# Two graph layers on one core: a rebuilt prologue, 13 of 16 groups of scores on TensorE, and statistics on ScalarE

**Profile.** The page is one execution under the profiler, slowest core; times in us unless marked ns, Lnnn a source line. Parts: engine busy times, 40 slices in busy tenths (PEclk is TensorE's granted clock), DMA queues, the critical chain, the costliest instruction groups (busy, mean ns, idle before and its releaser), DMA issues.

```text
span 1256.7 us, 33636 instructions
## 1 busy us (share of the span) xinstructions
PE 1220.4 (97%) x14879; PEld 971.6 (77%) x14879; DVE 925.8 (74%) x1273; ACT 123.3 (10%) x324; POOL 148.6 (12%) x273
## 2 busy tenths in 40 slices
PE   5899989999999999999999999999999999999997
PEld 5799989989988988888888888887788544444443
DVE  7899998798798779778967797678777553563322
ACT  6580010010001000000100010000100100000000
POOL 3213111111111111121111111100000000000000
PEclk9999999999999999999999999999999999999999
DMA  9999999999999999999999997831100663953402
GB/s 184 114 179 166 176 174 175 169 192 174 167 180 159 147 147 169 148 134 155 143 135 126 141 108 87 75 46 35 36 35 2 211 258 98 367 220 135 171 30 69
DMA packets 105847, 177.06 MB, mean 141 GB/s; under 512 B 8592, under 2 KB 41552, under 8 KB 105696
## 3 DMA queue, kind: packets, MB, share of 16 engines
q0 software_dynamic: 38944, 75.06, 55.8%
q1 hardware_dynamic: 39504, 79.74, 18.5%
q10 hardware_dynamic: 27248, 20.06, 5.2%
HBM read 326.31 MB, written 49.84 MB: 299 GB/s over the span
## 4 chain that ended last, share of the span: by engine, by line
PE 76%; DVE 2%; issue 0%; ACT 0%; DVEq 0%
PE fp_bank L1474 19%; PE fp_bank L1446 15%; PE fp_bank L1419 14%; PE fp_bank L1417 13%; PE fp_bank L1421 13%; DVE fp_seen L1131 1%; PE fp_bank L1464 1%; PE fp_bank L1500 1%; PE fp_bank L1456 0%; DVE fp_both L1111 0%; DVE fp_xin L1153 0%; DVE fp_xin L1158 0%; DVE fp_ef L1381 0%; ACT fp_values L931 0%; DVE fp_ef L1386 0%
## 5 line engine op out<-in xcount | busy, mean ns | idle before, releaser
L1111 DVE SCALAR_TENSOR_TENSOR fp_both<-fp_rise,fp_pair,fp_a 128x1024 f32<-128x1024 f32 x511 | 630.4, 1280 | 157.1 <-issue 155.7
L1417 PE MATMUL fp_bank<-fp_ef,fp_both 128*128 128x129 f16 x4096 | 716.8, 219 | 11.1 <-DVE fp_both L1111 8.2
L1419 PE MATMUL fp_bank<-fp_ef,fp_both 128*128 128x129 f16 x4096 | 717.3, 223 | 0.0
L1421 PE MATMUL fp_bank<-fp_ef,fp_both 128*128 128x129 f16 x4096 | 716.6, 218 | 0.0
L1417 PEld LDWEIGHTS fp_bank<-fp_ef,fp_both 128*128 128x128 f16 x4096 | 396.7, 97 | 26.4 <-issue 12.9
L1419 PEld LDWEIGHTS fp_bank<-fp_ef,fp_both 128*128 128x128 f16 x4096 | 399.2, 97 | 13.1
L1421 PEld LDWEIGHTS fp_bank<-fp_ef,fp_both 128*128 128x128 f16 x4096 | 407.9, 100 | 0.0
L1045 POOL DMA_DIRECT2D fp_a<-in_adjG x256 | 135.4, 532 | 665.4 <-DMA fp_a<-in_adjG 351.4
L1446 PE MATMUL fp_bank<-fp_a,fp_values 128*128 128x512 fp8e4 x896 | 211.6, 379 | 0.0
L1474 PE MATMUL fp_bank<-fp_a,fp_values 128*128 128x512 fp8e4 x832 | 184.5, 381 | 0.0
L1474 PEld LDWEIGHTS fp_bank<-fp_a,fp_values 128*128 128x128 f16 x832 | 81.6, 98 | 95.0 <-issue 1.1
(11 more groups left out here) (117 smaller groups left out, 390.1 us busy)
## 6 DMA issues: line engine op xcount, KB each, us to landing
fp_a<-in_adjG POOLq DMA_DIRECT2D x256, 256.0 KB, 36.2
a_scratch<-fp_a SPq DMA_DIRECT2D x144, 256.0 KB, 26.2
fp_a<-a_scratch SPq DMA_DIRECT2D x52, 512.0 KB, 6.0
fp_both<-a_scratch SPq DMA_DIRECT2D x20, 512.0 KB, 6.4
fp_values<-in_x SPq DMA_DIRECT2D x8, 512.0 KB, 7.9
fp_xin<-in_x ACTq DMA_DIRECT2D x8, 512.0 KB, 27.2
x_scratch<-fp_xin ACTq DMA_DIRECT2D x8, 512.0 KB, 27.0
fp_ef<-x_scratch POOLq DMA_DIRECT2D x2, 2048.0 KB, 18.8
```

The source lines that it names most:

```text
L1111: nc.vector.scalar_tensor_tensor(out=both[:, n % MASKS, jj, :, :].rearrange("p w k -> p (w k)").bitcast(F32), in0=rise[:, i % 2, :], scala ...
L1417: nc.tensor.matmul(acc(i, t), hi, ef[:, j, 0, :], start=fresh, stop=False, skip_group_check=True)
L1419: nc.tensor.matmul(acc(i, t), hi, ef[:, j, 1, :], start=False, stop=False, skip_group_check=True)
L1421: last = nc.tensor.matmul(acc(i, t), lo, ef[:, j, 0, :], start=False, stop=False, skip_group_check=True)
```

**Timings so far.**

| | before |
|---|---|
| median of 3 runs | 1257.61 us (1256.44 to 1258.38) |
| profiled execution: time, span | 1258.44 us, 1256.7 us |
| TensorE busy | 1220.4 us (97%) |
| VectorE busy | 925.8 us (74%) |
| ScalarE busy | 123.3 us (10%) |
| GpSimd busy | 148.6 us (12%) |
| chain that ended last | PE 76%, DVE 2% |

**Reference program.**

```python
# x: (8192, 128) f32; adj: (8192, 8192) int32 of 0 and 1, about 0.1% ones; a: (256, 1); w1: (128, 128)
h = relu(layernorm(x))
e = leaky_relu(h @ a[:128] + (h @ a[128:]).T, 0.01)
x = x + softmax(where(adj > 0, e, -9e15), axis=1) @ h
h = relu(layernorm(x))
x = x + (adj == 1) @ (h @ w1) + (adj == 2) @ (h @ w2) + (adj == 3) @ (h @ w3) + bias
```

**Modification.**

- The identity that the transposes need is made by VectorE out of 33 small fills and 4 subtractions, no longer by GpSimd.
- TensorE runs 24 dense products ahead of its first transposes, three behind each group of scores, and three instead of four behind the last.
- TensorE takes 13 of 16 groups of scores (not 5, 10 and 15). ScalarE centres all 16 groups and copies each transposed group three groups later (before two); it centred 14 before.
- The first piece of x is split in two; GpSimd's loads of the adjacency wait until the sixth piece has landed.
- Reciprocals of the source weights (`weights_back`) and the least score (`least_score`) move from ahead of unit 0 to behind units 1 and 3; the products that use the reciprocals come one unit later.
- In each block `measure` moves from VectorE to ScalarE as 16 activations with sums and one of the negated means; VectorE turns the sum of squares into a variance at position 9 (10 in block 1), `shifts` stays at 10 (11 in block 1). The last block's measure stays on VectorE.

```diff
--- before.py
+++ after.py
@@ -35,14 +35,15 @@
 H = NB // 2
 KC = LC // CH
 NLC = NT // LC
-BY_DVE = (3, 6, 9, 14, 15)
+BY_DVE = (5, 10, 15)
 BY_PE = [k for k in range(NCH) if k not in BY_DVE]
 NPE = len(BY_PE)
 PARTS = [slice(0, 2), slice(2, 4), slice(4, LC)] + [slice(g * LC, (g + 1) * LC) for g in range(1, NLC)]
-PE_RUNS = [(0, 2), (4, 5), (7, 8), (10, 12), (13, 13)]
-NEASED = 14
-DVE_ORDER = [("stats", 0), ("stats", 1), ("stats", 2), ("stats", 3), ("dot", 3), ("stats", 4), ("stats", 5), ("dot", 6),
-             ("stats", 6), ("dot", 9), ("stats", 7)]
+PE_RUNS = [(0, 4), (6, 9), (11, 13), (14, 14)]
+PIECES = [(0, 4), (4, 8)] + [(c * LC, (c + 1) * LC) for c in range(1, NLC)]
+DVE_ORDER = [("stats", 0), ("stats", 1), ("stats", 2), ("stats", 3), ("stats", 4), ("stats", 5), ("stats", 6), ("dot", 5),
+             ("stats", 7), ("stats", 8), ("dot", 10)]
+COPY_LAG = 3
 EPS = 1e-5
 SLOPE = 0.01
 SPREAD = 8.0
...
@@ -61,7 +62,8 @@
 PART_AT = 28
 MASKS = 3
 PART = 3
-BUSY = (4, 1, 6, 2)
+BUSY = (3, 1, 6, 2)
+EARLY, BETWEEN = 24, 3
 LOW = -3.0e38
 
 F32 = mybir.dt.float32
...
@@ -844,8 +848,8 @@
         with nc.Block() as block:
             @block.sync
             def _(sp):
-                for c in range(NLC):
-                    sp.dma_start(h[:, span(c), 0:D], tiles[:, span(c), :]).then_inc(loaded[c], 16)
+                for c, (first, last) in enumerate(PIECES):
+                    sp.dma_start(h[:, first:last, 0:D], tiles[:, first:last, :]).then_inc(loaded[c], 16)
                 for n in range(NU):
                     i, pos, p = UNITS[n]
                     if n == 0:
...
@@ -902,6 +906,18 @@
                         nc.scalar.activation(part[:, half, :], near(half), ACT.Identity, bias=bcol[:, 0:1],
                                              scale=unscale[:, 0:1]).then_inc(part_out, 1)
 
+                def measure(i):
+                    act.sem_inc(act_step, 1)
+                    for t in range(TB):
+                        nc.scalar.activation(tmp[:, t, :], xin[:, t, :], ACT.Copy, accum_out=total[:, t:t + 1]
+                                             ).then_inc(added, 1)
+                    act.wait_ge(added, (i + 1) * TB)
+                    nc.scalar.activation(away1[:, :], total[:, :], ACT.Copy, scale=-1.0 / D).then_inc(centred, 1)
+                    act.wait_ge(centred, i + 1)
+                    for t in range(TB):
+                        nc.scalar.activation(tmp[:, t, :], xin[:, t, :], ACT.Square, bias=away1[:, t:t + 1],
+                                             accum_out=square[:, t:t + 1]).then_inc(squared, 1)
+
                 def root(i):
                     act.wait_ge(biased, i + 1)
                     nc.scalar.activation(std[:, :], var[:, :], ACT.Sqrt).then_inc(rooted, 1)
...
@@ -972,20 +988,22 @@
                         act.wait_ge(scored, m - 1)
                     nc.scalar.activation(hT[:, m % 2, :], bank[:, m % 2, :], ACT.Copy).then_inc(hT_ready0, 1)
 
-                act.dma_start(rise[:, 1, 0:2 * D], a_rows.partition_broadcast(P)).then_inc(across_in, 16)
                 act.wait_ge(warmed, 1)
                 nc.scalar.activation(warm[:, :], warm[:, :], ACT.Sqrt).then_inc(warmed, 1)
-                for k in range(NEASED):
-                    act.wait_ge(centred0, k // KC + 1)
+                for k in range(NCH):
+                    act.wait_ge(centred0, next(c for c, (first, last) in enumerate(PIECES) if k * CH < last) + 1)
                     for t in range(k * CH, (k + 1) * CH):
                         nc.scalar.activation(h[:, t, 0:D], h[:, t, 0:D], ACT.Relu, bias=away[:, t:t + 1]
                                              ).then_inc(eased, 1)
-                    if k >= 2 and k - 2 in BY_PE:
-                        transfer(k - 2)
-                transfer(NEASED - 2)
+                    if k == 1:
+                        act.dma_start(rise[:, 1, 0:2 * D], a_rows.partition_broadcast(P)).then_inc(across_in, 16)
+                    if k - COPY_LAG in BY_PE:
+                        transfer(k - COPY_LAG)
                 act.wait_ge(biased0, 1)
                 nc.scalar.activation(std0[:, :], var0[:, :], ACT.Sqrt).then_inc(rooted0, 1)
-                transfer(NEASED - 1)
+                for k in range(NCH - COPY_LAG, NCH):
+                    if k in BY_PE:
+                        transfer(k)
                 act.wait_ge(warmed, 2)
                 nc.scalar.activation(warm[:, :], warm[:, :], ACT.Exp).then_inc(warmed, 1)
                 act.wait_ge(bounded, 1)
...
@@ -1010,6 +1028,9 @@
                     if i + 1 < NB:
                         rise_for(i + 1)
                     keep_rows(i - 1)
+                    if i > 1:
+                        act.wait_ge(turned, (i - 1) * 2)
+                    measure(i - 1)
                     root(i - 1)
                     norm(i - 1)
                     fetch(i)
...
@@ -1047,14 +1068,11 @@
                                    ).then_inc(adj_in[n % FLIGHT], 16)
 
                 pool.dma_start(aw[:, :], a2).then_inc(a_in, 16)
-                nc.gpsimd.memset(ident[:, :], 0.0).then_inc(made, 1)
-                pool.wait_ge(made, 1)
-                nc.gpsimd.affine_select(out=ident[:, :], in_=ident[:, :], compare_op=ALU.not_equal, fill=1.0,
-                                        base=0, pattern=[[-1, P]], channel_multiplier=1).then_inc(made, 1)
                 nc.gpsimd.memset(ones[:, :], 1.0).then_inc(wide_one, 1)
                 nc.gpsimd.memset(seen[:, :], 0).then_inc(unseen, 1)
                 pool.dma_start(wt[:, :], w1).then_inc(w_in, 16)
                 pool.dma_start(bcol[:, :], bias.unsqueeze(1)).then_inc(b_in, 16)
+                pool.wait_ge(loaded[5], 16)
                 for n in range(KEPT):
                     load(n)
                 pool.wait_ge(ended, 5)
...
@@ -1158,22 +1176,27 @@
                         nc.vector.scalar_tensor_tensor(out=xin[:, t, :], in0=acc(i, t)[:, 0:D], scalar=inv[:, t:t + 1],
                                                        in1=xin[:, t, :], op0=ALU.mult, op1=ALU.add).then_inc(fin, 1)
 
-                def measure(i):
+                def measure_last():
                     for t in range(TB):
-                        dve.wait_ge(fin, i * FIN + TB + t + 1)
+                        dve.wait_ge(fin, (NB - 1) * FIN + TB + t + 1)
                         nc.vector.bn_stats(out=stats[:, t, :], in_=xin[:, t, :]).then_inc(counted, 1)
                     for t in range(TB):
-                        dve.wait_ge(counted, i * TB + t + 1)
+                        dve.wait_ge(counted, t + 1)
                         nc.vector.bn_aggr(out=mv[:, t, :], in_=stats[:, t, :]).then_inc(averaged, 1)
-                    dve.wait_ge(averaged, (i + 1) * TB)
+                    dve.wait_ge(averaged, TB)
                     nc.vector.tensor_scalar(var[:, :], mv[:, :, 1], EPS, None, ALU.add).then_inc(biased, 1)
+                    nc.vector.tensor_scalar(away1[:, :], mv[:, :, 0], -1.0, None, ALU.mult).then_inc(averaged, 1)
+                    dve.wait_ge(averaged, TB + 1)
+
+                def spreads(i):
+                    dve.wait_ge(squared, (i + 1) * TB)
+                    nc.vector.tensor_scalar(var[:, :], square[:, :], 1.0 / D, EPS, ALU.mult, ALU.add).then_inc(biased, 1)
 
                 def shifts(i):
                     dve.wait_ge(rooted, i + 1)
                     nc.vector.reciprocal(rstd[:, :], std[:, :]).then_inc(inverted, 1)
                     dve.wait_ge(inverted, i + 1)
-                    nc.vector.scalar_tensor_tensor(out=shift[:, :], in0=mv[:, :, 0], scalar=-1.0, in1=rstd[:, :],
-                                                   op0=ALU.mult, op1=ALU.mult).then_inc(shifted, 1)
+                    nc.vector.tensor_tensor(shift[:, :], away1[:, :], rstd[:, :], ALU.mult).then_inc(shifted, 1)
 
                 def tails(i):
                     for k in range(2):
...
@@ -1190,9 +1213,19 @@
                     nc.vector.tensor_scalar(wneg[:, :], wt[:, :], -1.0, None, ALU.mult).then_inc(ended, 1)
                     dve.wait_ge(ended, 2)
                     nc.vector.reduce_max(ends[:, 1:2], wneg[:, :], AX).then_inc(ended, 1)
+
+                def least_score():
                     nc.vector.tensor_scalar(nh2[:, :], h2c, -1.0, None, ALU.mult).then_inc(ended, 1)
                     dve.wait_ge(ended, 4)
                     nc.vector.reduce_max(ends[:, 2:3], nh2[:, :], AX).then_inc(ended, 1)
+
+                def weights_back():
+                    nc.vector.reciprocal(back[:, :], src[:, :]).then_inc(backed, 1)
+                    dve.wait_ge(backed, 1)
+                    nc.vector.tensor_copy(backs[:, :, 0], back[:, :]).then_inc(backed, 1)
+                    dve.wait_ge(backed, 2)
+                    nc.vector.tensor_tensor(backs[:, :, 1], back[:, :], backs[:, :, 0],
+                                            ALU.subtract).then_inc(backed, 1)
 
                 def weight_scale():
```

(87 more changed lines are left out.)

**Estimate beforehand.** The prediction took TensorE to bound the kernel after the prologue. Gains of 3.7 + 0.5 + 0.6 - 0.6 + 2 = 6.2 us gave 1251.4 us, between 1247 and 1257.

**Effect.** The edit cost 0.86% of the run time.

The changed kernel took 1269.55 us (median of 4, 1268.78 to 1271.19) against 1257.34 us before (median of 4, 1256.44 to 1258.38), 12.2 us more. The ratio on record is 1.0086, with a 95% interval of 1.0049 to 1.0123. It is slower by about 0.9%.

A forecast was written before the change was run, and what follows sets the result against it.

The forecast's parts named there:

- the cost of a group: Prologue, TensorE's groups of scores: 2.42 us halved to 1.2 us, plus 0.9 us of three dense products, about 2.1 us.
- the time ahead of the first weighted product moves the end one for one: Whole kernel: TensorE bounds it after the prologue, so moving the first weighted product moves the end nearly one for one.
- The earlier start of centring: Prologue, ScalarE: the half-size first piece lets centring begin near 7.5 us, where it began at 9.67 us before.
- ScalarE would set the pace with the clock up: Prologue: ScalarE's 16 centrings of 1.2 us and 13 copies of 0.60 us, 27 us, set the pace.
- The 3.7 us of earlier taking: End of the prologue: taking the scores starts some 3.7 us earlier than the 40.24 us before.
- the shorter chain from taking to that product: Up to the first mask: perhaps 0.5 us from the clock, 0.6 us from reciprocals and least score leaving the path.
- The moved statistics and reciprocals: Block starts: statistics moved to ScalarE save perhaps 2 us of waits; reciprocals give perhaps 0.6 us back in the first block.
- the 7.9 us: From 56 us to the end: the sum of TensorE's waits for VectorE, taken as the only listed ones.
- The way to end slower that the prediction named: Prologue: clock stays at or falls to 1.2 GHz, 13 groups cost 3.8 us each, about 1275 us; slower: chance 0.10.

**Why the prediction was wrong.**

The forecast was 1251.4 us, 6.2 us faster; the kernel took 1269.55 us, 12 us slower.

The main cause: TensorE's clock fell from 2.4 to 1.2 GHz near 13.5 us, after 2.08 us in which TensorE had no work, and stayed there until 61 us. The three dense products meant to hold it up then cost twice as much and brought nothing. A group of scores (four transposes on TensorE, their copy by ScalarE, eight small products) took 3.65 us of TensorE, where it takes 1.91 us with the clock up and 2.45 us at the low clock without dense products. Filling the 2.08 us with twelve unread dense products brought the kernel to 1248.1 us; removing the gap by having ScalarE copy one group later rather than three brought it to 1246.7 us. They are 21.5 and 22.8 us faster than the changed kernel, and 10 and 11 us faster than the kernel before.

The step that failed was the cost of a group: "halving a group's 2.42 us gives 1.2 us, and three dense products at the faster rate add up to 0.9 us: about 2.1 us". The sum was sound where its condition held (1.91 us, measured with the gap filled), but it took for granted that 24 early products and three per group give TensorE the upper clock for the whole prologue. The early products did bring the clock up (four transposes at 9.25 us took 0.60 us, against 1.09 us at the low clock). But the prediction never asked what TensorE would do between its second transposes and the first copy. The diff tells: the first copy now stands on ScalarE behind the centring of the fourth group. That centring waited 2.09 us for VectorE's statistics and ended only at about 12.4 us, while the transposes were done at 10.9 us. With the copy one group later ScalarE waited 0.43 us for the first transposes; with the copy three groups later TensorE waited 2.08 us for the first copy.

Point by point:

- That the time ahead of the first weighted product moves the end one for one held: it began 15.9 us later, the rest took 3.3 us less, and the sum is the 12.6 us between the two profiled executions.
- The earlier start of centring was under-sized (5.41 us, forecast 7.5).
- That ScalarE would set the pace with the clock up held only in part. With the gap filled TensorE's timeline lists no wait for ScalarE between its groups; with the copy one group later it waited for centring twice, 0.68 and 0.48 us.
- The 3.7 us of earlier taking became 14.4 us of later taking. With the clock up (copy one group later) taking started at 35.17 us, 5.1 us earlier than in the kernel before, and the first weighted product at 41.70 us, 7.9 us earlier. The other 2.8 us are the shorter chain from taking to that product, for which the faster clock and the moved reciprocals had been put at 0.5 + 0.6 = 1.1 us; how the 2.8 us divide was not taken apart.
- The moved statistics and reciprocals: the stretch behind the first weighted product became 3.3 us shorter, and TensorE's listed waits for masks went from 7.9 to 4.4 us. The forecast was 2 us less 0.6 us. How much of it belongs to which move was not taken apart. The prediction called the 7.9 us the only listed waits for VectorE; the trace before lists 3.5 us more, for another tile (`fp_ef`), of which 3.1 us were left after.
- The way to end slower that the prediction named was the one that came: the clock falls back, and each of 13 groups costs 3.8 us. It measured 3.65 us. Its time, 1275 us, was 5 us too high. A chance of 0.10 for ending slower was too small: nothing in the trace of the kernel before showed three dense products per group holding a clock.

A rival cause, that a group's products are too thin for the upper clock, gap or no gap, is true of groups without dense products: with the copy one group later and no dense products between the groups the clock fell at 14.9 us, though no wait of TensorE was longer than 0.25 us, and the kernel took 1252.5 us. It isn't the cause of the measured loss, as with three products and no gap the clock held in all four executions (1246.1 to 1246.9 us). What stays open is the margin: with six products per group and a gap of 2.58 us the clock fell in the profiled execution, but in three of ten most likely not (1255.2 to 1256.0 us at a mean granted clock of 0.998); and with the gap filled by dense products one execution in four took 1270.7 us at a mean granted clock of 0.978, and why that one fell isn't shown.

The Trainium skill, "TensorE: Matmul & The Clock Gate", section "HAM oscillation — how this bites in real kernels", tells of a matmul kernel in which waits for data make the clock drop, so that the work behind each wait starts cold. This case's trace agrees that a wait can cost the clock, but here the wait was for another engine's copy, 2.08 us, and the work behind it began at the upper clock and lost it about half a microsecond later. The same page of the Trainium skill, in its section "Wait — 56ns, not 53.3ns?", gives 215.7 ns from one 512-column product to the next when warm. The twelve products of the filled gap agree: from 10.70 us to the next product at 13.29 us they took 0.216 us each.

**What to carry to other kernels.**

Dense filler products pay only where they bring the clock up or hold it; where they do neither they are pure cost, here 15.3 us. Bringing it back can cost more than it gives: six per group did so and took 1257.1 us, none at all took 1254.3 us. So before adding them, walk TensorE's stream from the last filler to the first real work that depends on another engine, and close every hole, by filler or by having the other engine do its part earlier. A lag that keeps one engine from waiting moves the wait to the other: look at the first turn of such a pipeline, not at its steady state.

**What was unexpected of the hardware.**

- Keeping the clock and getting it back are different demands. Without a gap, three 512-column products per group kept it up (1.91 us a group, in seven of eight executions of two kernels), but with a gap they didn't restore it once it had fallen at 13.5 us; it came back only at 61.3 us, in the dense products that began at 57 us. Six per group restored it in about 7 us in the profiled execution, from 14.8 to 21.6 us.
- A TensorE that the profile shows busy can lose the clock. Transposes and 2-column products in f32 filled 0.79 to 1.00 of each microsecond from 11 to 15 us in the kernel with the copy one group later and no dense products between the groups, and the clock fell at 14.9 us. In these traces the busy share doesn't tell whether the clock will hold.
- In these profiles the granted clock can't be believed ahead of its first change. In the kernel without dense products ahead of or between the groups the column says 1.00 over a stretch in which four transposes took 1.09 us; with the gap filled they took 0.60 us under the same 1.00. In the changed kernel it says 1.00 from the start, but the weight loads of the early dense products begin 0.43 us apart up to 6.59 us, and the next eleven take 2.32 us, 0.21 us each: the clock rose only there. The view by stretches of the kernel without those dense products, and two rows of the changed kernel's timeline:

```profile
20.00:25.00 5.00, 5.00 (x27) 5.00 (x26) 4.96 (x31) 4.59 (x15) 1.19 (x3) 1.00 1.06 107
...
6.17 0.15 PEld L1550 LDWEIGHTS fp_bank<-fp_dense 128*128 128x128 f16 x1 [0.28 <-issue]
6.59 2.32 PEld L1550 LDWEIGHTS fp_bank<-fp_dense 128*128 128x128 f16 x11 [0.28 <-issue]
```
